# Causal masks of an attention kernel: matmuls of TensorE against a maximum and a minimum on VectorE

## The chip, the cores and the metric

One core of one Trainium2 chip. The metric is the device time of one execution in microseconds; the kernel before has a median of 3675.89 us over 3 runs (3674.2 to 3676.05).

## What is computed

The reference is a layer of three parts on x of shape (4, 1024, 256): half a mixture-of-experts block (8 experts, each token to one), an attention, and the expert block again. The change lies in the attention. For each of 4 batches and 16 heads (width 96 for queries and keys, 32 for values), three attentions share the queries:

```python
a1 = _attn(q, k1, v1, causal=True)    # keys from a latent
a2 = _attn(q, ks, vs, causal=False)   # 64 chosen tokens
a3 = _attn(q, kw, vw, causal=True)    # keys from x
out = g[:, 0] * a1 + g[:, 1] * a2 + g[:, 2] * a3
```

`_attn` scales the scores by 1/sqrt(96), sets those of later keys to the lowest float where it is causal, takes the softmax over the keys and multiplies by the values.

## The kernel before

The expert blocks, the latents and the choice of tokens come before and after; none of them is touched. `attention` works on groups of 4 heads (HG = 4): 4 batches x 4 groups make 16 turns of one loop on each engine (`Fori(0, B * G)`), behind a short prologue that does the projections and the maxima of the first head alone. A turn computes four heads of group n and, between them, the projections of group n+1.

Each head needs two passes over its scores. The first finds the maximum of each query's row: `maxima_piece` on TensorE (L1766) multiplies a tile of 128 queries by up to 512 keys into one of two buffers of psM; `maxima_piece` on VectorE (L1538) reduces that to one column of `parts`. There are 25 pieces for a head (`MAXIMA`, L1088): 12 for each causal attention (8 query tiles, one or two banks of 512 keys), of which 8 hold the diagonal, and one for the chosen keys. `merge` (L1549) joins them, TensorE transposes the result (L1857, MAXROW), ScalarE copies it and sends it by DMA into a row of the queries, so that the second pass subtracts it inside the matmul. The second pass has keys in rows: `scores` (L1787) multiplies 128 keys by up to 512 queries into a ring of three banks psS, ScalarE takes the exponential into `prob` (L1711), which is double-buffered by key tile p, and `values` (L1803) multiplies it by the values and a column of ones into psO (PV). VectorE copies psO out at the head's end (L1599).

On the diagonal tiles the causal mask is one more matmul that adds to what is in PSUM: in the first pass 32768 times the identity by a triangle of -65504 (L1784), in the second the same with the operands exchanged (L1799). Both have 128 columns. There are 8 key tiles or query tiles, two causal attentions and two passes, so 32 of them for each head.

The order is written out by a planner, `group_plan` (L1136), and all engines walk the same list: the units S (scores) and PV of a head in order, with MAX pieces of the next head, the projections (G), ROPE, JOIN, MIX, INVERT and OUT spread between them. PV of tile p comes behind all score units of tile p+1. TensorE may begin a MAX piece when the reduction two pieces before has counted `m_red`; a score unit when the exponential three units before has counted `exp_done`. One bank psG serves all projections; it is freed by ScalarE or by VectorE (`bank_free`). Each engine takes its work strictly in order, so a wait on VectorE holds everything that it has behind it.

The lines that the prediction follows are L1784, L1799 (masks), L1781 and L1775 (maxima on TensorE), L1795 to L1797 (scores), L1808 (PV), L1852 (the chosen product), L1546, L1543 and L1552 (reductions and merge), L1527 and L1513 (splits and turns), L1599, L1663 (the maxima's DMA), L1308 (the mask's load) and L1363 (store of the mix).

Of the kernel before, what the change touches and what calls it, by code (L numbers as in the profile page):

```python
# [17 lines left out]
F16 = mybir.dt.float16  # L18
I32 = mybir.dt.int32
# [4 lines left out]
P = 128  # L24
# [75 lines left out]
def constants():  # L100

    ident = np.eye(P, dtype=np.float32)
    upto = np.triu(np.ones((P, P), np.float32))
    inv = (1.0 / np.power(10000.0, np.arange(0, ROPE, 2) / ROPE)).astype(np.float32)
    angle = np.outer(np.arange(T, dtype=np.float32), inv)
    cos, sin = np.cos(angle), np.sin(angle)
    big = (32768.0 * ident).astype(np.float16)
    later = np.arange(P)[:, None] < np.arange(P)[None, :]
    hide = np.where(later, -65504.0, 0.0).astype(np.float16)
    return {  # L110
        "c_ident": ident,
        "c_upto": upto,
        "c_expert": np.tile(np.arange(E, dtype=np.float32), (P, GT)),
        "c_keep": np.tile(np.arange(KEEP, dtype=np.float32), (P, 1)),
        "c_cosT": np.tile(cos.T, (HG, 1)).astype(np.float32),
        "c_sinT": np.tile(sin.T, (HG, 1)).astype(np.float32),
        "c_cos": cos.astype(np.float32),
        "c_sin": sin.astype(np.float32),
        "c_shift": np.stack([np.stack([np.full((HG, T), SHIFT if r == k else 0.0, np.float16) for r in range(3)])
                             for k in range(3)]),  # L120
        "c_mask": np.concatenate([big, hide], axis=1),
    }
# [1070 lines left out]
def attention(nc, consts, s):  # L1193
# [7 lines left out]
    with ExitStack() as ctx:  # L1201
        def sb(n, shape, dt=F32):
            return ctx.enter_context(nc.sbuf_tensor("a_" + n, shape, dt))
# [8 lines left out]
        ident, mask = sb("ident", [P, P]), sb("mask", [P, 2, P], F16)  # L1212
# [20 lines left out]
        o_val, o_inv = sb("o_val", [P, 3, T]), sb("o_inv", [P, 3, T])  # L1233
        sums = sb("sums", [SR, P])
        mix, zero = sb("mix", [P, HL, T], F16), sb("zero", [P, 1])
# [8 lines left out]
        s_mm, exp_done, pv_mm = sem("s_mm"), sem("exp_done"), sem("pv_mm")  # L1244
        v_copied, o_out, o_moved = sem("v_copied"), sem("o_out"), sem("o_moved")
# [4 lines left out]
        CONSTS = 16 * (4 + 3)  # L1250
# [11 lines left out]
        NPV = HG * GT  # L1262
        SLOT_DMAS = 3 + 3 + 3 + 2
# [42 lines left out]
        def _(sp):  # L1306
            sp.dma_start(ident[:, :], consts["c_ident"]).then_inc(const_in, 16)
            sp.dma_start(mask[:, :, :], consts["c_mask"].rearrange("p (a q) -> p a q", a=2)).then_inc(const_in, 16)  # L1308
# [194 lines left out]
        def _(dve):  # L1503
# [34 lines left out]
            def maxima_piece(turns, before, n):  # L1538

                k, i, c = MAXIMA[n]  # L1540
                dve.wait_ge(m_mm, turns + (before + 1))
                if k == CHOSEN_KEYS:
                    ins = dve.tensor_reduce(maxima[:, 2 * GT:3 * GT], psM[:, before % 2, :].rearrange("p (i k) -> p i k", k=KEEP), AX, ALU.max)  # L1543
                else:
                    w = min((i + 1) * P - c * BANK, BANK)
                    ins = dve.tensor_reduce(parts[:, k, c, i:i + 1], psM[:, before % 2, 0:w], AX, ALU.max)  # L1546
                ins.then_inc(m_red, 1)
# [6 lines left out]

            def invert(n):

                dve.wait_ge(sums_in, n * 16 + 32)
                dve.wait_ge(gates_in, n * 16 + 16)
                steps = Steps(dve, inverted, n)
                steps.one(dve.reciprocal(sums[:, :], sums[:, :]))  # L1560
                dve.tensor_scalar(sums[:, :], sums[:, :], gates[:, 0:1], QSC, ALU.mult, ALU.mult).then_inc(inverse, 1)
# [20 lines left out]
            with dve.Fori(0, B * G) as n:  # L1582
                done = q = a = heads = 0
                for x in plan:
# [9 lines left out]
                    if x[0] == "OUT":  # L1594
                        j = x[1]
                        dve.wait_ge(pv_mm, n * NPV + (j + 1) * GT)

                        dve.wait_ge(o_moved, n * (64 * HG) + 64 * j)
                        dve.tensor_copy(o_raw[:, :], psO[:, :]).then_inc(o_out, 1)  # L1599
                    if x[0] == "INVERT":  # L1600
                        invert(n)
# [113 lines left out]
        def _(pe):  # L1715
# [50 lines left out]
            def maxima_piece(j, n, turns, before):  # L1766
# [10 lines left out]
                else:  # L1777
                    keys = (K1, KW)[k]
                    w = min((i + 1) * P - c * BANK, BANK)
                    diagonal = (i * P) // BANK == c  # L1780
                    last = pe.matmul(psM[:, buf, 0:w], Q[0:D, j, 0, i * P:(i + 1) * P],  # L1781
                                     keys[0:D, j, 0, c * BANK:c * BANK + w], start=True, stop=not diagonal)
                    if diagonal:
                        last = pe.matmul(psM[:, buf, w - P:w], mask[:, 0, :], mask[:, 1, :], start=False, stop=True)  # L1784
                last.then_inc(m_mm, 1)

            def scores(j, k, p, c, u):  # L1787
# [6 lines left out]
                diagonal = k != CHOSEN_KEYS and a == p * P  # L1794
                pe.matmul(out, keys[:, j, 0, tile], Q[:, j, 0, cols], start=True, stop=False)  # L1795
                pe.matmul(out, keys[0:D, j, 0, tile], Q[0:D, j, 1, cols], start=False, stop=False)  # L1796
                last = pe.matmul(out, keys[0:D, j, 1, tile], Q[0:D, j, 0, cols], start=False, stop=not diagonal)  # L1797
                if diagonal:
                    last = pe.matmul(psS[:, u % RING, a - c * BANK:a - c * BANK + P], mask[:, 1, :], mask[:, 0, :],  # L1799
                                     start=False, stop=True)  # L1800
                return last
# [32 lines left out]
            with pe.Fori(0, B * G) as n:  # L1834
                a = d = done = u = heads = 0
                for x in plan:
# [37 lines left out]
                    elif kind == "PV":  # L1874
# [5 lines left out]
                        pe.wait_ge(exp_done, n * NU + unit_of[(j, WINDOW_KEYS, p, HB - 1)] + 1)  # L1880
                        values(j, p).then_inc(pv_mm, 1)
# [121 lines left out]
```

## Time and profile before

| | |
|---|---|
| median of 3 runs | 3675.89 us |
| profiled execution, its own time | 3674.43 us |
| its span, first to last instruction | 3672.8 us |
| mean granted TensorE clock | 0.91 |
| TensorE, VectorE, ScalarE, GpSimd busy | 82%, 47%, 37%, 23% |
| instructions | 62275 |

Busy is the share of the span in which an engine has an instruction running; a matmul's row contains the time in which it drains, in which the next one already streams. PEld is the loading of weights, which may lie beside a matmul. "Idle before" names what ended an engine's idle time. Waits and semaphore instructions are not counted as busy. L12 is line 12 of the kernel.

### The profile page before, as it was taken

The numbers are of one execution on the slowest core, as the hardware profiler recorded it, in microseconds if no ns is written. First come the engines' busy times: TensorE is split into PE (matmuls) and PEld (weight loads), VectorE is DVE, ScalarE is ACT, GpSimd is POOL, SyncE is SP. The second block draws the span as 40 slices with busy tenths as digits, with TensorE's granted clock in tenths as the row PEclk, the third lists the DMA queues.
The fourth block names the chain that finished last, engine by engine and source line by source line (L and its number), as shares of the span: only waits on it lengthen the run. The fifth ranks groups of instructions, "written<-read, shape, count | busy, mean of one in ns | idle before, by whom it ended". The sixth has DMA issues, their size and how long they took to land. (4 is left out here: it accounts for less than half of the span.)

```text
span 3672.8 us, 62275 instructions
## 1 busy us (share of the span) xinstructions
PE 3017.1 (82%) x20067; PEld 1654.1 (45%) x20067; DVE 1725.5 (47%) x3482; ACT 1343.8 (37%) x2762; POOL 842.1 (23%) x684
## 2 busy tenths in 40 slices
PE   4797153389999999999999999999999999474992
PEld 4575133134444444444444444444444444263772
DVE  4454563144545545454454544444545445334444
ACT  1443230134444444444444444444444344202441
POOL 4001310322304213032131231421304213003004
PEclk9998575589999999999999999999999999775996
DMA  3433522133142231431313313133142231453333
GB/s 145 171 111 112 175 86 59 54 105 92 41 113 73 66 99 33 113 85 53 100 40 105 94 49 104 61 87 94 39 112 76 63 99 33 130 189 136 112 114 103
DMA packets 166440, 342.20 MB, mean 93 GB/s; under 512 B 39447, under 2 KB 104825, under 8 KB 159511
## 3 DMA queue, kind: packets, MB, share of 16 engines
q1 hardware_dynamic: 151292, 306.71, 27.7%
q0 software_dynamic: 8960, 27.23, 2.1%
q10 hardware_dynamic: 5915, 4.59, 0.4%
q8 instruction: 174, 2.85, 0.3%
q14 instruction: 99, 0.81, 0.1%
HBM read 183.75 MB, written 65.11 MB: 68 GB/s over the span
## 5 line engine op out<-in xcount | busy, mean ns | idle before, releaser
L1546 DVE TENSOR_REDUCE a_parts<-a_psM 128x1 f32<-128x512 f32 (+3 forms) x1560 | 822.4, 554 | 777.4 <-PE a_psM L1784 607.8
L1711 ACT ACTIVATE a_prob<-a_psS 128x512 f32<-128x512 f32 (+3 forms) x1536 | 737.0, 490 | 1034.8 <-PE a_psS L1799 776.3
L1808 PE MATMUL a_psO<-a_prob,a_V 128*64 128x512 f32 (+3 forms) x3072 | 626.2, 502 | 0.0
L1795 PE MATMUL a_psS<-a_Q,a_K 99*128 99x512 f16 (+3 forms) x768 | 255.8, 333 | 57.7 <-issue 46.3
L1781 PE MATMUL a_psM<-a_K,a_Q 96*128 96x512 f16 (+3 forms) x780 | 255.8, 335 | 45.4 <-DVE a_parts L1546 28.3
L1291 POOL TENSOR_TENSOR a_o_val<-a_o_val,a_o_inv 128x1024 f32<-128x1024 f32 x48 | 111.6, 2353 | 702.6 <-DMA a_o_inv<-s_inverses 702.6
L1808 PEld LDWEIGHTS a_psO<-a_prob,a_V 128*64 128x64 f32 x3072 | 183.1, 135 | 173.8 <-issue 122.2
L1795 PE MATMUL a_psS<-a_Q,a_KW 99*128 99x512 f16 (+3 forms) x768 | 258.1, 336 | 0.1
L1796 PE MATMUL a_psS<-a_Q,a_KW 96*128 96x512 f16 (+3 forms) x768 | 256.1, 333 | 0.0
L1796 PE MATMUL a_psS<-a_Q,a_K 96*128 96x512 f16 (+3 forms) x768 | 255.8, 333 | 0.0
L1781 PE MATMUL a_psM<-a_KW,a_Q 96*128 96x512 f16 (+3 forms) x780 | 249.7, 334 | 6.7 <-DVE a_parts L1546 6.2
L1797 PE MATMUL a_psS<-a_Q,a_K 96*128 96x512 f16 (+3 forms) x768 | 254.3, 331 | 0.0
L1797 PE MATMUL a_psS<-a_Q,a_KW 96*128 96x512 f16 (+3 forms) x768 | 253.3, 330 | 0.0
L1784 PE MATMUL a_psM<-a_mask 128*128 128x128 f16 x1040 | 234.4, 226 | 0.0
L1799 PE MATMUL a_psS<-a_mask 128*128 128x128 f16 x1024 | 226.7, 221 | 0.0
L1527 DVE SCALAR_TENSOR_TENSOR a_parts<-a_psG,a_cos 128x512 f32<-128x512 f32 (+1 forms) x170 | 101.4, 596 | 184.7 <-PE a_psG L1723 164.8
L1781 PEld LDWEIGHTS a_psM<-a_K,a_Q 96*128 96x128 f16 x780 | 76.7, 98 | 215.1 <-DVE a_parts L1546 130.1
L1781 PEld LDWEIGHTS a_psM<-a_KW,a_Q 96*128 96x128 f16 x780 | 71.3, 98 | 220.7 <-DVE a_parts L1546 123.2
L1723 PE MATMUL a_psG<-a_XB,a_W 128*128 128x512 f16 x612 | 155.6, 392 | 15.6 <-ACT a_max_rows L1661 7.3
L1470 POOL TENSOR_TENSOR a_VC<-a_CVs,a_zero 64x32 f32<-64x32 f32 x68 | 15.8, 232 | 610.2 <-ACT a_oc_raw L1655 610.2
L1455 POOL TENSOR_TENSOR a_parts<-a_parts 128x512 f32<-128x512 f32 (+1 forms) x85 | 91.7, 1079 | 223.4 <-DVE a_parts L1528 180.5
L1599 DVE COPY a_o_raw<-a_psO 128x1024 f32<-128x1024 f32 x64 | 78.0, 1220 | 130.5 <-PE a_psO L1808 130.5
(313 smaller groups left out, 4781.0 us busy)
## 6 DMA issues: line engine op xcount, KB each, us to landing
a_Q<-a_Qs SPq DMA_DIRECT2D x204, 128.0 KB, 2.8
a_KW<-a_Ws SPq DMA_DIRECT2D x204, 128.0 KB, 2.6
a_o_inv<-s_inverses SPq DMA_DIRECT2D x51, 512.0 KB
1w<-in_L_ffn_W SPq DMA_DIRECT2D x18, 1024.0 KB, 8.8
a_W<-s_wsplit SPq DMA_DIRECT2D x18, 1024.0 KB, 5.1
a_XB<-s_xt SPq DMA_DIRECT2D x18, 1024.0 KB, 7.7
2w<-in_L_ffn_W SPq DMA_DIRECT2D x18, 1024.0 KB, 8.8
a_K<-s_kr SPq DMA_DIRECT2D x68, 256.0 KB, 3.8
```

Of the source, the lines that this page charges most:

```text
L1291: engine.tensor_tensor(o_val[:, k, :], o_val[:, k, :], o_inv[:, k, :], ALU.mult).then_inc(weighed, 1)
L1527: dve.scalar_tensor_tensor(into[:, by_cos, :], half, scale, cos[:, c * BANK:c * BANK + n], ALU.mult, ALU.mult)
L1546: ins = dve.tensor_reduce(parts[:, k, c, i:i + 1], psM[:, before % 2, 0:w], AX, ALU.max)
L1711: act.activation(prob[:, pair % 2, k, at:end], tile, ACT.Exp, scale=EXP_SCALE).then_inc(exp_done, 1)
L1723: last = pe.matmul(out, l, r, start=(i == 0), stop=(i == len(terms) - 1))
L1781: last = pe.matmul(psM[:, buf, 0:w], Q[0:D, j, 0, i * P:(i + 1) * P], keys[0:D, j, 0, c * BANK:c * BANK + w], start=True, stop=not diagonal)
L1784: last = pe.matmul(psM[:, buf, w - P:w], mask[:, 0, :], mask[:, 1, :], start=False, stop=True)
L1795: pe.matmul(out, keys[:, j, 0, tile], Q[:, j, 0, cols], start=True, stop=False)
L1796: pe.matmul(out, keys[0:D, j, 0, tile], Q[0:D, j, 1, cols], start=False, stop=False)
L1797: last = pe.matmul(out, keys[0:D, j, 1, tile], Q[0:D, j, 0, cols], start=False, stop=not diagonal)
L1799: last = pe.matmul(psS[:, u % RING, a - c * BANK:a - c * BANK + P], mask[:, 1, :], mask[:, 0, :], start=False, stop=True)
L1808: last = pe.matmul(psO[64 * k:64 * k + 64, a:(c + 1) * BANK], V[:, k, j, p, :], prob[:, (j * GT + p) % 2, k, a:(c + 1) * BANK], start=(p = ...
```

## The change

TensorE's mask matmuls go, in both passes. In the first pass the diagonal pieces are reduced by an instruction that adds a triangle (0 or -3.0e38) from SBUF to the scores and takes the maximum in one go; it also writes its sums, as bf16, to a buffer that nobody reads. Its wait for TensorE is carried by a semaphore increment of its own ahead of it. In the second pass the unmasked exponentials are written, and then VectorE takes the minimum of the corner of 128 x 128 with 0 above the diagonal and 3.0e38 elsewhere, for both causal attentions in one instruction (`limit_corner`), once for each tile p; it stands in VectorE's order at the first score unit of tile p+1 (for p = 7 at the second unit of the chosen keys), and PV waits for it. The constants: two of fp32 (128x512 and 128x128) in place of one of fp16 (128x256). To make room, `mix` lies in the third plane of `o_inv`, and the inversion on VectorE waits for its store.

```diff
-        "c_mask": np.concatenate([big, hide], axis=1),
+        "c_hide": hide,
+        "c_limit": limit,
...
+        mix = o_inv[:, 2, :].bitcast(F16).rearrange("p (l t) -> p l t", l=HL)
...
+        limit_at = {("S", j, LATENT_KEYS, p + 1, ((p + 1) * P) // BANK) if p + 1 < GT else ("S", j, CHOSEN_KEYS, 0, HB - 1): (j, p)
+                    for j in range(HG) for p in range(GT)}
...
                 dve.wait_ge(m_mm, turns + (before + 1))
+                if k != CHOSEN_KEYS and (i * P) // BANK == c:
+                    dve.sem_inc(m_seen, 1)
...
-                    ins = dve.tensor_reduce(parts[:, k, c, i:i + 1], psM[:, before % 2, 0:w], AX, ALU.max)
+                    if (i * P) // BANK == c:
+                        ins = dve.tensor_tensor_reduce(unused[:, before % 2, 0:w], psM[:, before % 2, 0:w], hide[:, BANK - w:BANK], 1.0, -3.0e38,
+                                                       ALU.add, ALU.max, parts[:, k, c, i:i + 1])
+                    else:
+                        ins = dve.tensor_reduce(parts[:, k, c, i:i + 1], psM[:, before % 2, 0:w], AX, ALU.max)
...
+            def limit_corner(j, p, exponentials):
+
+                dve.wait_ge(exp_done, exponentials)
+                corner = prob[:, (j * GT + p) % 2, :, p * P:(p + 1) * P]
+                dve.tensor_tensor(corner, corner, limit[:, :].unsqueeze(1).broadcast_to([P, 2, P]), ALU.min).then_inc(limited, 1)
...
                 dve.wait_ge(gates_in, n * 16 + 16)
+                dve.wait_ge(mix_stored, n * 16)
...
+                    if x in limit_at:
+                        j, p = limit_at[x]
+                        limit_corner(j, p, n * NU + unit_of[(j, WINDOW_KEYS, p, (p * P) // BANK)] + 1)
...
-                                     keys[0:D, j, 0, c * BANK:c * BANK + w], start=True, stop=not diagonal)
-                    if diagonal:
-                        last = pe.matmul(psM[:, buf, w - P:w], mask[:, 0, :], mask[:, 1, :], start=False, stop=True)
+                                     keys[0:D, j, 0, c * BANK:c * BANK + w], start=True, stop=True)
...
-                last = pe.matmul(out, keys[0:D, j, 1, tile], Q[0:D, j, 0, cols], start=False, stop=not diagonal)
-                if diagonal:
-                    last = pe.matmul(psS[:, u % RING, a - c * BANK:a - c * BANK + P], mask[:, 1, :], mask[:, 0, :],
-                                     start=False, stop=True)
-                return last
+                return pe.matmul(out, keys[0:D, j, 1, tile], Q[0:D, j, 0, cols], start=False, stop=True)
...
                         pe.wait_ge(exp_done, n * NU + unit_of[(j, WINDOW_KEYS, p, HB - 1)] + 1)
+                        pe.wait_ge(limited, n * NPV + (j * GT + p + 1))
                         values(j, p).then_inc(pv_mm, 1)
```

## Rows read from the trace of the kernel before

**Rows 1.** The page, part 1: busy time and share of the span.

```profile
PE 3017.1 (82%) x20067; PEld 1654.1 (45%) x20067; DVE 1725.5 (47%) x3482; ACT 1343.8 (37%) x2762; POOL 842.1 (23%) x684
```

**Rows 2.** Windows (stretch: us; PE, PEld, DVE, ACT, POOL busy; PEclk, DMA, GB/s).

```profile
1964.30:2114.49 150.19, 142.47 (x936) 67.52 (x937) 73.86 (x137) 64.00 (x129) 38.25 (x30) 0.99 0.28 78
2110.50:2114.50 4.00, 0.58 (x5) 0.01 (x1) 0.33 (x1) 0.60 (x1) 0.79 (x2) 1.00 0.58 129
2114.50:2119.00 4.50, 4.50 (x19) 2.16 (x20) 0.86 (x3) 1.68 (x3) 0.00 (x0) 0.62 0.44 97
```

**Rows 3.** The page, part 5: the mask matmuls.

```profile
L1784 PE MATMUL a_psM<-a_mask 128*128 128x128 f16 x1040 | 234.4, 226 | 0.0
L1799 PE MATMUL a_psS<-a_mask 128*128 128x128 f16 x1024 | 226.7, 221 | 0.0
```

**Rows 4.** Timeline at the end of a turn's last head (start, us, what).

```profile
2104.49 0.22 PE L1784 MATMUL a_psM<-a_mask 128*128 128x128 f16 x1
...
2104.55 0.27 PE L1795 MATMUL a_psS<-a_Q,a_K 99*128 99x256 f16 x1
...
2104.75 0.69 DVE L1546 TENSOR_REDUCE a_parts<-a_psM 128x1 f32<-128x512 f32 x1 [0.70 <-PE a_psM L1784]
...
2105.38 0.69 DVE L1543 TENSOR_REDUCE a_maxima<-a_psM 128x8 f32<-128x512 f32 x1
...
2105.66 0.87 PE L1808 MATMUL a_psO<-a_prob,a_V 128*64 128x384 f32 x4
...
2106.10 0.19 DVE L1552 TENSOR_REDUCE a_maxima<-a_parts 128x16 f32<-128x32 f32 x1
...
2106.45 0.28 PE L1857 MATMUL a_psG<-a_ident,a_maxima 128*24 128x128 f32 x1
...
2106.57 0.22 PE L1795 MATMUL a_psS<-a_Q,a_K 99*128 99x128 f16 x1
...
2106.98 0.22 PE L1799 MATMUL a_psS<-a_mask 128*128 128x128 f16 x1
```

**Rows 5.** Waits of TensorE from 963.8 to 3014.5: total us, times, longest.

```profile
PE a_psM L1781 <- DVE a_parts L1546: 27.0, 56, 0.6
...
PE a_psM L1775 <- DVE a_parts L1546: 4.1, 13, 0.3
...
PE a_psG L1852 <- DVE a_Qs L1513: 6.9, 13, 0.5
...
PEld a_psM L1781 <- DVE a_parts L1546: 209.2, 335, 0.9
```

**Rows 6.** Timeline behind a value product: three maxima pieces.

```profile
2017.46 0.39 PE L1781 MATMUL a_psM<-a_KW,a_Q 96*128 96x512 f16 x1
...
2017.94 1.29 DVE L1546 TENSOR_REDUCE a_parts<-a_psM 128x1 f32<-128x512 f32 x2 [1.55 <-PE a_psM L1784]
...
2018.69 0.23 PE L1781 MATMUL a_psM<-a_K,a_Q 96*128 96x128 f16 x1 [0.57 <-DVE a_parts L1546]
```

**Rows 7.** Groups of VectorE's instructions, by form.

```profile
L1546 DVE TENSOR_REDUCE a_parts<-a_psM 128x1 f32<-128x512 f32 x576 | 388.2, 688 | 248.2 <-PE a_psM L1784 125.8 <-PE a_psM L1781 119.7
...
L1527 DVE SCALAR_TENSOR_TENSOR a_parts<-a_psG,a_cos 128x512 f32<-128x512 f32 x96 | 66.3, 690 | 111.4 <-PE a_psG L1723 111.4
...
L834 DVE TENSOR_TENSOR l_normed<-l_lat,l_ss 128x256 f32<-128x256 f32 x4 | 1.7, 418 | 0.0
...
L1027 DVE TENSOR_TENSOR_SCAN t_rank<-t_ones,t_chosen 4x1024 f32<-4x1024 f32 x1 | 2.3, 2278 | 0.0
...
L1025 DVE MATCH_VALUE_LOAD t_left<-t_best,t_left 4x8 f32 x7 | 0.6, 79 | 0.2
```

**Rows 8.** Timeline: the last value product and the copy behind it.

```profile
2109.08 0.38 PE L1808 MATMUL a_psO<-a_prob,a_V 128*64 128x128 f32 x2
...
2109.60 1.23 DVE L1599 COPY a_o_raw<-a_psO 128x1024 f32<-128x1024 f32 x1 [3.31 <-PE a_psO L1808]
```

**Rows 9.** Timeline of the sync queue: the mask's constant.

```profile
643.77 0.43 SPq L1308 DMA_DIRECT2D a_mask<-c_mask  x1
```

More of the change, by code:

```diff
@@ L18 @@
 F16 = mybir.dt.float16
+BF16 = mybir.dt.bfloat16
 I32 = mybir.dt.int32
@@ L106, in constants @@
     cos, sin = np.cos(angle), np.sin(angle)
-    big = (32768.0 * ident).astype(np.float16)
     later = np.arange(P)[:, None] < np.arange(P)[None, :]
-    hide = np.where(later, -65504.0, 0.0).astype(np.float16)
+    hide = np.concatenate([np.zeros((P, BANK - P)), np.where(later, -3.0e38, 0.0)], axis=1).astype(np.float32)
+    limit = np.where(later.T, 0.0, 3.0e38).astype(np.float32)
     return {
@@ L1211, in attention @@
         K99 = D + 3
-        ident, mask = sb("ident", [P, P]), sb("mask", [P, 2, P], F16)
+        ident, hide, limit = sb("ident", [P, P]), sb("hide", [P, BANK]), sb("limit", [P, P])
+        unused = sb("unused", [P, 2, BANK], BF16)
         cos, sin = sb("cos", [P, T]), sb("sin", [P, T])
@@ L1233, in attention @@
         o_val, o_inv = sb("o_val", [P, 3, T]), sb("o_inv", [P, 3, T])
+        mix = o_inv[:, 2, :].bitcast(F16).rearrange("p (l t) -> p l t", l=HL)
         sums = sb("sums", [SR, P])
-        mix, zero = sb("mix", [P, HL, T], F16), sb("zero", [P, 1])
+        zero = sb("zero", [P, 1])
         psS, psO = pb("psS", [P, RING, BANK]), pb("psO", [P, T])
@@ L1244, in attention @@
         s_mm, exp_done, pv_mm = sem("s_mm"), sem("exp_done"), sem("pv_mm")
+        limited, m_seen = sem("limited"), sem("m_seen")
         v_copied, o_out, o_moved = sem("v_copied"), sem("o_out"), sem("o_moved")
@@ L1249, in attention @@
         set_, set_sums, inverted = sem("set"), sem("set_sums"), sem("inverted")
-        CONSTS = 16 * (4 + 3)
+        CONSTS = 16 * (5 + 3)
         plan, first = group_plan(), first_plan()
@@ L1307, in _ @@
             sp.dma_start(ident[:, :], consts["c_ident"]).then_inc(const_in, 16)
-            sp.dma_start(mask[:, :, :], consts["c_mask"].rearrange("p (a q) -> p a q", a=2)).then_inc(const_in, 16)
+            sp.dma_start(hide[:, :], consts["c_hide"]).then_inc(const_in, 16)
+            sp.dma_start(limit[:, :], consts["c_limit"]).then_inc(const_in, 16)
             sp.dma_start(cos[:, :], consts["c_cosT"]).then_inc(const_in, 16)
@@ L1779, in maxima_piece @@
                     w = min((i + 1) * P - c * BANK, BANK)
-                    diagonal = (i * P) // BANK == c
                     last = pe.matmul(psM[:, buf, 0:w], Q[0:D, j, 0, i * P:(i + 1) * P],
-                                     keys[0:D, j, 0, c * BANK:c * BANK + w], start=True, stop=not diagonal)
-                    if diagonal:
-                        last = pe.matmul(psM[:, buf, w - P:w], mask[:, 0, :], mask[:, 1, :], start=False, stop=True)
+                                     keys[0:D, j, 0, c * BANK:c * BANK + w], start=True, stop=True)
                 last.then_inc(m_mm, 1)
@@ L1793, in scores @@
                 cols = slice(a, (c + 1) * BANK)
-                diagonal = k != CHOSEN_KEYS and a == p * P
                 pe.matmul(out, keys[:, j, 0, tile], Q[:, j, 0, cols], start=True, stop=False)
                 pe.matmul(out, keys[0:D, j, 0, tile], Q[0:D, j, 1, cols], start=False, stop=False)
-                last = pe.matmul(out, keys[0:D, j, 1, tile], Q[0:D, j, 0, cols], start=False, stop=not diagonal)
-                if diagonal:
-                    last = pe.matmul(psS[:, u % RING, a - c * BANK:a - c * BANK + P], mask[:, 1, :], mask[:, 0, :],
-                                     start=False, stop=True)
-                return last
+                return pe.matmul(out, keys[0:D, j, 1, tile], Q[0:D, j, 0, cols], start=False, stop=True)
             def values(j, p):
```

## The prediction, made before the change was run

> **What bounds the kernel now.** I read the page first: TensorE is busy for 82% of the span, VectorE for 47% [rows 1]. The share hides a cover: a matmul row contains the tail in which it drains, so TensorE's true occupancy has to be read from starts, not from durations. Next the windows. The attention's main loop runs 16 times, and one turn takes 150.19 us, with TensorE busy 142.47, VectorE 73.86, ScalarE 64.00 and GpSimd 38.25 [rows 2]. So in the two thirds of the span that the change touches, TensorE is the pacemaker, VectorE has half its time free, and the other two are far from mattering. The granted clock is 0.99 of full speed over the turn; it falls only behind the loop's edge: TensorE does almost nothing for 4 us, then runs at 0.62 on average over the next 4.5 [rows 2]. That is a price of the edge, which the change leaves alone.
>
> Then the waits of TensorE over 2050.7 us, 13.65 turns: 56 times, some 4 in each turn (5 with the 13 ahead of the chosen keys), it ran dry because the VectorE reduction had not yet freed one of psM's two buffers; 335 weight loads stood before that same semaphore while the array still had something to stream [rows 5]. So the two engines are coupled loosely now, with little slack in about 25 places of a turn.
>
> **What is removed.** The mask matmuls show 226 and 221 ns each and 461 us together, 2064 of them [rows 3]. That is not what they cost. At a head's end eight matmuls of 128 columns, two of them masks, start one behind the other: 2106.57 for the first, 2106.98 for the eighth, seven steps in 0.41 us, 0.058 us each; the mask at 2104.49 likewise holds the next start back by 0.06 [rows 4]. Their weight loads lie beside the streaming. Of the 2064, 16 stand before the loop. In the loop 16 turns x 4 heads x 32 = 2048, and 2048 x 0.058 = **118.8 us**, 7.4 in each turn, if TensorE is what the time waits for everywhere.
>
> **What is added on VectorE.** First the reductions that now add the triangle, 64 in each turn, of 128 to 512 columns (320 on average). The trace has no instruction that combines two tensors and reduces. From below: a two-operand instruction from PSUM and SBUF of 512 columns takes 690 ns against 688 for the reduction [rows 7], so nothing more; a gain is excluded, as it passes over the same elements. From above: the running scan takes 2278 ns for 1024 elements, twice the pitch of the others [rows 7], which would be 320 x 1.04 = 0.33 us more. Without bearing on these ends: the Trainium skill (VectorE: DVE Perf Modes, section Two Vector instructions with no wait between them) says that an operation which also writes out its accumulator is two instructions, the main one and an accumulator read; no row here shows it. The nearest small second instruction of the trace is the value load before a replace, 79 ns [rows 7]. I take full pitch plus 0.08, since a maximum is a reduction and reductions run at full pitch here, and keep both ends.
>
> Second, the wait now belongs to a semaphore increment ahead of each of them. An instruction with its own wait starts 0.04 us behind its matmul: the mask ends at 2104.71, the reduction starts at 2104.75 [rows 4]. Where the wait stands in front, as at the copy of psO, it is 2109.46 to 2109.60, 0.14 [rows 8]. So 0.10 more, bounds 0 and 0.15. Together **0.18 us** for each diagonal piece in the chain matmul, VectorE, next matmul, less the mask's 0.058 that was in that chain.
>
> Third, the limits: 32 in each turn, 128x256 with both operands in SBUF; 418 ns is shown for exactly this size [rows 7]: 13.4 us of VectorE in a turn. VectorE then has 73.9 + 13.4 + 64 x 0.08 = 92.4 us of work in a turn of some 147: 63%.
>
> **What of that reaches TensorE**, per turn:
> - The waits that are real today, 5 in a turn [rows 5]. The model is the three pieces behind a value product: start 2017.46, reduction 2017.94, the third matmul 2018.69 after 0.57 idle [rows 6]. The chain grows by 0.18 against the saving that I have credited, and half of these stretches hide a second mask, 0.03. 5 x 0.21 = 1.05 us, x16 = 17.
> - PV now waits for the limit. Each limit stands in VectorE's queue at the next score unit, and behind its wait for the exponentials stand the maxima pieces. For most products the exponentials are done before VectorE gets there, and four score units or a 1 us product of the step before cover the 0.42. Two places have no cover. In the last head of a turn the limit of p=5 falls between the reduction at 2104.75 and the chosen one at 2105.38; it would end about 2105.95, while its product starts at 2105.66, and the merge at 2106.10 and the transpose at 2106.45 follow later by as much [rows 4]: 0.45, once. PV3 has two diagonal reductions and the limit ahead of it: about 0.1 in each of four heads. 0.85, x16 = 14.
> - The slack places: 25 weight loads in a turn stand before a reduction's semaphore today, 4 to 5 run dry. A limit ahead, or two slow pieces, pushes some of the other 20 over. Bounds 0 and 20 x 0.3; I take 6 x 0.3 = 1.8, as there are 32 limits but most stand ahead of a wide score unit. x16 = 29. This is the term that I know least.
> - The general bank psG is held by VectorE for splits and turns; the chosen product waits for one of these once in a turn [rows 5]. 0.4, x16 = 6.
>
> Outside the loop: the first head's 16 diagonal pieces run back to back with the reductions, 16 x 0.15 = 2.4; one more constant is issued, 0.43 [rows 9], and is larger. 3 us. On the sync queue nothing else moves: the mix takes the third plane of o_inv, and VectorE's inversion waits for the store of the turn before, which is a whole turn old. The extra semaphore wait before PV on TensorE costs nothing: products with three waits start as promptly as those with one, and what releases them is the term above. GpSimd and ScalarE: nothing added; ScalarE gets its scores 0.058 earlier.
>
> **Sum**: -118.8 + 17 + 14 + 29 + 6 + 3 = about -50 us. The profiled execution took 3674.43 us with a span of 3672.8, 1.5 under the median of 3675.89; so 3624 for it and 3625 for the median.
>
> **Rivals.**
> 1. *The limits and slower reductions vanish in VectorE's free half.* For it: 63% load. Then only the terms of 17 and 3 remain: 3675.9 - 99 = 3577, at best 3560. Against it: two psM buffers hold only two pieces ahead.
> 2. *VectorE becomes the pacemaker: slower.* If the reduction with the triangle runs at the scan's pitch, each costs 0.33 more, 21 us in a turn; VectorE has 114 of 147 us, and in the first four fifths of a head, where the pieces stand, nearly all of the time. About half of the 21 would show: 10.6 - 3.1 = 7.5 in a turn, +120: 3795. It decides where each diagonal piece costs about 0.30 us more than before instead of 0.18: at half shown, 64 x 0.10 x 0.5 eats the 3.1 us that are left. Between the two lie times of 3680 to 3720. The Trainium skill (Vector Engine (DVE) Microarchitecture Reference, section Points that are easy to get wrong) warns that this kind of instruction with two non-bf16 SBUF sources runs at half throughput. Here one source is PSUM, and no row shows the case.
> 3. *Saving and waits cancel*, the slack places at 12 or more in a turn and PV waiting in all heads: 4.6 more on each turn would be too much, 3.1 gives nothing: 3676 +- 7.
> 4. *The masks were hidden, the change does nothing for TensorE.* Against: the starts one behind the other [rows 4]. Its time is rival 3's, and its chance is in it.
>
> **Chances.** The forecast (3590 to 3668) 0.57; rival 1 0.12; rival 2 0.19; rivals 3 and 4 0.12. A difference of 0.2%, 7 us, is about what a measurement of this kernel can tell from none. The forecast and rival 1 are faster: 0.68 with the rest of the edges; same 0.11; slower 0.21. The range takes in rival 1 and the near half of rival 2: 3575 to 3715.
>
> **What would show it.** Right: the turn near 147 us with TensorE busy near 136; L1784's and L1799's rows gone, 2064 matmuls fewer; the diagonal rows of 512 near 0.69 to 0.77; limits near 0.42; PE waiting on VectorE's reductions more often than 4 times in a turn, but under 12; a new wait of PV on the limits of some 0.3 to 0.5 in the last head of a turn. Wrong: diagonal rows of 512 above 1 us; VectorE above 75% of a turn; waits of PV on a limit in every step; or a granted clock under 0.97 over a turn, which would mean that the new gaps cost clock beside their own length.

## The result, and the profile after

Before 3675.05 us (3671.21 to 3676.05, four runs), after **3728.98 us** (3713.63 to 3737.39, four runs): ratio 1.0144, 95% interval 1.0106 to 1.0182. The change costs 54 us. The forecast was 3625, and 3715 was the end of its range: sign and range both failed. The profiled execution is the fastest of the four, 3713.63 with a span of 3712.0, 39 above that of before; what is read below in the trace has to explain 39.

The other 15 us are in three executions without a trace, and their clocks say where to look. They took 3722.76, 3735.19 and 3737.39 us at mean granted clocks of 0.907, 0.903 and 0.902; the profiled one had 0.908, and the profiled kernel before 0.910. The span times (1 - clock) is the full-speed time that the lower clock withheld, an estimate: 342 us for the fastest execution and 366 for the slowest, 24 to 25 apart, and their times are 24 apart (the rounding of the clock moves each estimate by up to 2). The kernel before comes to 331.

The page's part 1, and then one turn of the main loop in the columns of [rows 2]:

```profile
PE 2932.8 (79%) x18003; PEld 1516.7 (41%) x18003; DVE 1970.8 (53%) x5034; ACT 1334.6 (36%) x2762; POOL 854.5 (23%) x684
```

```profile
1958.30:2110.90 152.60, 138.24 (x819) 59.16 (x817) 90.76 (x237) 63.89 (x130) 39.26 (x30) 0.99 0.28 80
```

The 2064 masks are gone (20067 less 18003), and TensorE is busy 4.2 us less in a turn. But the turn takes 152.60 instead of 150.19: 2.4 x 16 turns is 39, so the loop holds all of the 39. TensorE is idle for 14.4 us of the turn where it was idle for 7.7. VectorE works 90.76 us, 59% of the turn; it is far from being the pacemaker, and the clock is still 0.99. So the time has gone into waits. TensorE's, from 958.3 to 3010.9 us, 13.45 turns:

```profile
PE a_psO L1824 <- DVE a_prob L1573: 71.4, 81, 3.6
PE a_psM L1804 <- DVE a_parts L1557: 49.0, 98, 0.7
...
PE a_psG L1868 <- DVE a_Qs L1521: 9.1, 14, 0.7
...
PE a_psM L1799 <- DVE a_parts L1560: 6.4, 13, 0.5
...
PE a_psM L1804 <- DVE a_parts L1560: 3.6, 10, 0.8
```

Against [rows 5], waits on the reductions went from 69 to 121, 5 to 9 in a turn, and from 2.3 to 4.4 us. New and larger is the first line: the value product (PV) waits for the limit 6 times in a turn, 5.3 us. The forecast had 0.85 us there. VectorE's groups by form tell the unit prices:

```profile
L1557 DVE CUSTOM_DVE_ANT_0 a_unused<-a_psM,a_hide 128x512 bf16<-128x512 f32 x260 | 177.5, 688 | 153.1 <-PE a_psM L1804 153.0
...
L1557 DVE DVE_READ_ACCUMULATOR2_ANT a_parts<- 128x1 f32 x1040 | 85.6, 82 | 0.0
```

The reduction with the triangle is 688 ns, to the nanosecond the plain one's [rows 7], with an accumulator read of 82 ns behind it. The limit's times, smallest, median and largest, are from the view of its line:

```profile
L1573 DVE TENSOR_TENSOR a_prob<-a_prob,a_limit x512: 411/421/2599, 765.9 to 3197.1; 128x256 f32<-128x256 f32 x171
```

Its median of 421 ns is near the 418 that I took from [rows 7]. Its maximum is six times that, and its mean, on the page, is 575 ns:

```profile
L1573 DVE TENSOR_TENSOR a_prob<-a_prob,a_limit 128x256 f32<-128x256 f32 x512 | 291.8, 575 | 116.6 <-ACT a_prob L1735 116.6
```

Both troubles stand together in the timeline near the end of a turn's first head:

```profile
2009.01 1.47 PE L1747 MATMUL a_psG<-a_XB,a_W 128*128 128x512 f16 x6
...
2010.51 0.60 ACT L1664 ACTIVATE a_Ws<-a_psG 128x512 f16<-128x512 f32 x1 [2.85 <-PE a_psG L1747]
...
2011.01 0.66 ACT L1735 ACTIVATE a_prob<-a_psS 128x256 f32<-128x256 f32 x2
2011.14 0.69 DVE L1521 SCALAR_TENSOR_TENSOR a_Ws<-a_psG,a_Ws 128x512 f16<-128x512 f32 x1 [2.03 <-ACT a_Ws L1664]
2011.75 0.18 DVE L1566 TENSOR_REDUCE a_maxima<-a_parts 128x16 f32<-128x32 f32 x1
2011.84 0.41 DVE L1573 TENSOR_TENSOR a_prob<-a_prob,a_limit 128x256 f32<-128x256 f32 x1
2012.31 0.20 PEld L1824 LDWEIGHTS a_psO<-a_prob,a_V 128*64 128x64 f32 x4 [1.45 <-DVE a_prob L1573]
2012.31 0.87 PE L1824 MATMUL a_psO<-a_prob,a_V 128*64 128x384 f32 x4 [1.17 <-DVE a_prob L1573]
...
2016.58 2.91 DVE L1573 TENSOR_TENSOR a_prob<-a_prob,a_limit 128x256 f32<-128x256 f32 x2
2016.66 5.04 POOL L1298 TENSOR_TENSOR a_o_val<-a_o_val,a_o_inv 128x1024 f32<-128x1024 f32 x2 [41.13 <-DMA a_o_inv<-s_inverses]
```

**Place in the queue.** The reader is to follow VectorE from 2011.14. It waits for ScalarE's copy of a projection (L1664), makes the split (L1521) and the merge (L1566), and only then the limit, which takes its normal 0.41. The copy waits for the projection's six matmuls, and these stand on TensorE just ahead of the scores. The product, ready otherwise, is held for 1.17 us. **Length.** At 2016.58 two limits have one row of 2.91; the first ends at about 2016.99, the second takes some 2.5 us, beside GpSimd's multiplication of two tensors in SBUF.

In that turn the six waits of PV are 1.17 and 1.40 in the first head, 0.50 and 1.05 in the second, 0.51 in the third and 0.38 in the last. The 0.50 and the 0.51 each follow a limit of 1.10 us that stands beside GpSimd's rope join.

In 2 of some 15 turns the two troubles meet in one place, and the clock goes too. The timeline, and two windows in the columns of [rows 2]:

```profile
2168.74 0.69 DVE L1521 SCALAR_TENSOR_TENSOR a_Ws<-a_psG,a_Ws 128x512 f16<-128x512 f32 x1 [3.72 <-ACT a_Ws L1664]
2169.32 4.83 POOL L1298 TENSOR_TENSOR a_o_val<-a_o_val,a_o_inv 128x1024 f32<-128x1024 f32 x2 [42.97 <-DMA a_o_inv<-s_inverses]
2169.34 5.09 DVE L1573 TENSOR_TENSOR a_prob<-a_prob,a_limit 128x256 f32<-128x256 f32 x2
...
2172.00 0.79 PE L1824 MATMUL a_psO<-a_prob,a_V 128*64 128x256 f32 x4 [3.58 <-DVE a_prob L1573]
```

```profile
2168.20:2172.20 4.00, 0.42 (x6) 0.23 (x5) 3.46 (x3) 0.84 (x3) 2.88 (x2) 1.00 0.02 8
2172.20:2176.20 4.00, 4.00 (x13) 1.28 (x9) 2.23 (x1) 1.18 (x2) 4.00 (x2) 0.57 0.00 0
```

The limit stands behind the late split and then beside the multiplication, the product waits 3.58 us, the longest wait of its row above, and behind 4 us in which TensorE was busy for 0.42 the granted clock is 0.57 on the mean of the next 4, most of them at its lower level of 1.2 GHz. The other of the two falls, behind 2936.81, follows a wait of 3.38 us at the same place. The kernel before has no such second fall in its loop.

### The profile page after: what moved, and what is told of

It reads as the page before. It is cut to its first block and busy times, and to the rows that moved or that the text cites. A ratio compares the mean times of both kernels' runs of the same rounds, so it can differ in the third digit from the quotient of the medians.

```text
span 3712.0 us, 61780 instructions
## 1 busy us (share of the span) xinstructions
PE 2932.8 (79%) x18003; PEld 1516.7 (41%) x18003; DVE 1970.8 (53%) x5034; ACT 1334.6 (36%) x2762; POOL 854.5 (23%) x684
## 5 line engine op out<-in xcount | busy, mean ns | idle before, releaser
L1557 DVE CUSTOM_DVE_ANT_0 a_unused<-a_psM,a_hide 128x128 bf16<-128x128 f32 (+3 forms) x1040 | 497.9, 486 | 544.0 <-PE a_psM L1804 542.0
L1824 PE MATMUL a_psO<-a_prob,a_V 128*64 128x512 f32 (+3 forms) x3072 | 608.5, 502 | 84.4 <-DVE a_prob L1573 84.4
L1560 DVE TENSOR_REDUCE a_parts<-a_psM 128x1 f32<-128x512 f32 x520 | 357.0, 687 | 118.8 <-PE a_psM L1804 113.3
L1573 DVE TENSOR_TENSOR a_prob<-a_prob,a_limit 128x256 f32<-128x256 f32 x512 | 291.8, 575 | 116.6 <-ACT a_prob L1735 116.6
L1824 PEld LDWEIGHTS a_psO<-a_prob,a_V 128*64 128x64 f32 x3072 | 170.5, 135 | 294.5 <-DVE a_prob L1573 144.5
L1298 POOL TENSOR_TENSOR a_o_val<-a_o_val,a_o_inv 128x1024 f32<-128x1024 f32 x48 | 114.3, 2406 | 707.6 <-DMA a_o_inv<-s_inverses 707.6
L1815 PEld LDWEIGHTS a_psS<-a_Q,a_K 99*128 99x128 f16 x768 | 76.2, 99 | 130.2 <-issue 87.5
```

Source lines behind the costliest of these rows:

```text
L1298: engine.tensor_tensor(o_val[:, k, :], o_val[:, k, :], o_inv[:, k, :], ALU.mult).then_inc(weighed, 1)
L1557: ins = dve.tensor_tensor_reduce(unused[:, before % 2, 0:w], psM[:, before % 2, 0:w], hide[:, BANK - w:BANK], 1.0, -3.0e38, ALU.add, ALU.m ...
L1573: dve.tensor_tensor(corner, corner, limit[:, :].unsqueeze(1).broadcast_to([P, 2, P]), ALU.min).then_inc(limited, 1)
L1824: last = pe.matmul(psO[64 * k:64 * k + 64, a:(c + 1) * BANK], V[:, k, j, p, :], prob[:, (j * GT + p) % 2, k, a:(c + 1) * BANK], start=(p = ...
```

## The experiments

Diffs are against the kernel after, unless another is named. A wait summary of an experiment is TensorE's, from 963 to 3150 us, unless said otherwise; that is 14 to 15 turns.

### The two halves by themselves, and without either mask

The theory at this point, L in the expectations: the first pass pays, and the limits cost more than their masks. Its rival F puts the loss in the first pass.

First pass as changed, the second with its mask matmul:

```
+                last = pe.matmul(out, keys[0:D, j, 1, tile], ..., stop=not diagonal)
+                if diagonal:
+                    last = pe.matmul(psS[...], mask[:, 1, :], mask[:, 0, :], start=False, stop=True)
...
-                        limit_corner(j, p, ...)
...
-                        pe.wait_ge(limited, n * NPV + (j * GT + p + 1))
```

> The first pass as in the changed kernel (triangle added on VectorE), the second pass with its mask matmuls as before, no limits. Theory L (the loss sits in the limits of the second pass): 1024 masks of 0.058 us go (-59), and TensorE's dry waits on the reductions go from 4 to about 8 in a turn at 0.49 us (+31): 3640 to 3660. Rival F (the loss sits in the first pass, custom instruction plus accumulator read plus a wait of its own): 3690 or more.

Measured 3645.4 us, ratio 0.9921 (0.9903 to 0.9940). As expected, and **faster than both kernels**.

The other half, the limits with the first pass as it was:

```
-                        ins = dve.tensor_tensor_reduce(unused[...], psM[...], hide[...], 1.0, -3.0e38, ALU.add, ALU.max, parts[...])
...
+                    if (i * P) // BANK == c:
+                        last = pe.matmul(psM[:, buf, w - P:w], mask[:, 0, :], mask[:, 1, :], start=False, stop=True)
```

> The first pass as before, the second pass with the limits on VectorE and no mask matmuls. Theory L: -59 for the masks, +84 for PV's waits on the limits that the changed kernel's trace shows, and some 30 to 50 for maxima pieces held behind the limits: 3725 to 3755. Rival F: 3640 to 3660.

Measured 3793.15, ratio 1.0317 (1.0297 to 1.0338): the sign as expected, the size 38 us above the end of the range. The halves don't add up either: -29 and +119 against +54 together. The limits are longer here than in the kernel after:

```profile
L1569 DVE TENSOR_TENSOR a_prob<-a_prob,a_limit 128x256 f32<-128x256 f32 x512 | 330.1, 650 | 116.8 <-ACT a_prob L1731 116.8
```

and the clock is lower. Windows in the columns of [rows 2], first of this kernel: 1500 us of the loop, and two stretches some 40 us behind the edge of a turn, whose first scores start at 2025.72. Then the kernel after, 1500 us:

```profile
1300.00:2800.00 1500.00, 1374.33 (x8304) 605.76 (x8302) 872.12 (x1619) 607.24 (x1231) 374.39 (x287) 0.96 0.27 75
2065.00:2069.00 4.00, 1.51 (x14) 0.86 (x13) 2.47 (x3) 0.94 (x3) 2.98 (x2) 1.00 0.02 8
2068.00:2080.00 12.00, 11.30 (x37) 4.27 (x39) 6.35 (x8) 4.04 (x7) 11.68 (x6) 0.57 0.00 0
```

```profile
1300.00:2800.00 1500.00, 1353.05 (x7961) 580.60 (x7959) 872.64 (x2295) 625.91 (x1272) 382.18 (x294) 0.98 0.28 78
```

A second fall of the clock inside the turn is what the prediction had named as a sign of new gaps. This kernel has it in every turn of the loop, the kernel after in 2 of 15. It comes at the place shown above: the product waits 2.49 us for a limit beside GpSimd's multiplication, TensorE is busy for 1.51 of 4 us, and then the clock falls. By the estimate of the section before, the lower clock withheld 386 to 403 us in the four executions of this kernel and 342 to 366 in those of the kernel after, 40 between the middles of the two. That is as much as the 38 us above the expectation and as the 36 by which the halves miss their sum. No experiment separated the clock from the longer limits (650 ns against 575), and why they are longer here stays open.

The change without the limits, which leaves out the causal mask of the second pass:

```
-                    if x in limit_at:
-                        j, p = limit_at[x]
-                        limit_corner(j, p, n * NU + unit_of[...] + 1)
...
-                        pe.wait_ge(limited, n * NPV + (j * GT + p + 1))
```

> The changed kernel without the limits: the causal mask of the second pass is left out. Theory L: the masks' 119 us less the first pass's added waits of some 30 to 45: 3590 to 3610. Rival F: 3650 or more.

Measured 3613.85, ratio 0.9834 (0.9817 to 0.9850), 4 us above the expectation and far from its rival. TensorE's largest wait on the reductions there is

```profile
PE a_psM L1801 <- DVE a_parts L1557: 43.6, 74, 0.7
```

Against the kernel after, the limits cost 115 us.

The same, and the first pass too with plain reductions and their own wait, so that nothing is left of masks:

```
-                        ins = dve.tensor_tensor_reduce(unused[...], psM[...], hide[...], ...)
+                    ins = dve.tensor_reduce(parts[:, k, c, i:i + 1], psM[:, before % 2, 0:w], AX, ALU.max)
```

> No masks and nothing in their place: both causal masks are left out, the diagonal pieces are plain reductions with their own wait. It prices the term that the prediction began with. If each mask costs TensorE its 0.058 us and TensorE is what the time waits for: 119 less than before, 3556. If a third of them lies in stretches that VectorE closes: 3590.

Measured 3597.04, ratio 0.9792 (0.9775 to 0.9808). The masks were worth **78 us and not 119**. TensorE's windows from 1300 to 2800, without masks and before:

```profile
1300.00:2800.00 1500.00, 1408.41 (x8334) 611.77 (x8330) 755.30 (x1409) 657.62 (x1336) 386.10 (x305) 0.98 0.30 84
1300.00:2800.00 1500.00, 1427.50 (x9352) 674.88 (x9351) 738.29 (x1370) 638.96 (x1289) 381.94 (x300) 0.98 0.28 78
```

With turns of 144.9 and 150.2 us, TensorE is idle for 8.8 us of a turn instead of 7.3: 25 of the missing 41 us have become idle time. The rest is not accounted for. TensorE's largest wait on the reductions is

```profile
PE a_psM L1795 <- DVE a_parts L1554: 33.5, 60, 0.7
```

Over the same stretch of the kernel before it was 28.9 us in as many waits. So TensorE still runs dry some four times in a turn behind the plain reduction, as in [rows 5], but the growth of this one wait is only 5 us. The gap to the kernel without limits, 3613.85 - 3597.04 = 17 us, is what the triangle, its accumulator read and its wait cost; the ranges of the two kernels' executions leave 9 to 24.

### What the limit costs: its second operand or its place

The limit replaced by an instruction of the same place and 256 numbers, with one source; the product waits for it as before. VectorE also waits for its previous one before each, which the change doesn't do; so do the other kernels with one source:

```
+                        dve.wait_ge(limited, n * NPV + (j * GT + p))
...
-                dve.tensor_tensor(corner, corner, limit[...]..., ALU.min).then_inc(limited, 1)
+                dve.tensor_reduce(scrap[:, :], corner, AX, ALU.min).then_inc(limited, 1)
```

> The limit is replaced by a reduction over the same 256 numbers of the exponentials, which reads one tensor and not two (the causal mask of the second pass is left out; place, wait and counting stay). Theory S (the limit's rows of 1.1 to 2.6 us come from its second tensor in SBUF meeting GpSimd's two-tensor instructions): every row of it near 0.42 us, mean 575 falls to under 430 ns, and the time falls by 25 to 50: 3680 to 3705. Rival Q (the time is lost by the limits' place in the queue, whatever their duration): mean under 430 or not, the time stays within 10 of the changed kernel, 3720 to 3735.

Measured 3690.79 (ten executions, 3678.87 to 3710.11), ratio 1.0049 (1.0032 to 1.0065), as expected. Its line, and TensorE's wait for it:

```profile
L1574 DVE TENSOR_REDUCE a_scrap<-a_prob x512: 403/415/422, 768.7 to 3170.3; 128x2 f32<-128x256 f32 x171
```

```profile
PE a_psO L1826 <- DVE a_scrap L1574: 56.2, 57, 1.4
```

No row is above 422 ns, where the minimum reached 2599. That takes 38 us off between the medians. But PV still waits, 57 times for 56.2 us, with no long limit left; what stands ahead in VectorE's queue is.

So the place: the limits of tiles 5, 6 and 7 right behind the product of the tile before, ahead of split, merge and maxima:

```
+        limit_at = {x if p not in (5, 6, 7) else ("PV", j, p - 1): (j, p) for x, (j, p) in limit_at.items()}
```

> The changed kernel with the limits of tiles 5, 6 and 7 put right behind PV of the tile before in VectorE's order, so that they stand ahead of the projection's split and of the merge and not behind them. Theory Q (about half of PV's waits come from the limit standing behind a split that itself waits for ScalarE, 1.2 to 1.4 us each, two or three in a turn): 3.0 to 3.5 us less in a turn, 3670 to 3690. Rival S alone (only the shared read of the second tensor matters, place does not): 3720 to 3740.

Measured 3671.19, ratio 0.9988 (0.9979 to 0.9998): 58 us less than the change, within the expectation. The waits:

```profile
PE a_psM L1805 <- DVE a_parts L1558: 57.8, 110, 1.1
...
PE a_psM L1805 <- DVE a_parts L1561: 16.9, 15, 1.7
PE a_psO L1825 <- DVE a_prob L1574: 15.2, 30, 0.5
```

PV's wait is down from 5.3 us in a turn to 1.0. The middle line is new: once a turn a maximum is 1.1 us late, since a stretched limit now stands ahead of it. Moving them also made the limits a little shorter, 548 ns on the mean against 575.

Tile 4 moved as well, with (4, 5, 6, 7) in the same line:

> As the run before with the limit of tile 4 moved too. Theory Q: PV4's waits of 0.66 us in two heads go, but the limit now stands ahead of two maxima pieces: within 10 us of the run before. If the maxima pieces are what hurts: 15 to 30 us slower than it.

Measured 3665.2, ratio 0.9969 (0.9957 to 0.9980), 6 us under the run before, as expected.

Both together, the place of the move of three and the instruction with one source:

> One-source reduction in place of the limit (the causal mask of the second pass is left out) and tiles 5 to 7 moved. Theories S and Q together, additive: 3691 less 40 to 50: 3640 to 3655. If the two are one and the same wait (the stretched rows are those that stand behind splits): 3670 to 3690.

Measured 3625.55, ratio 0.9857 (0.9841 to 0.9873), 14 us under the additive expectation. The waits of VectorE's late maximum and of PV on the limit have both left the head of the list; of TensorE on the reductions there is

```profile
PE a_psM L1807 <- DVE a_parts L1559: 52.7, 105, 0.7
```

This gives the sum for the 115 us: place 58 (kernel after to this move) to 65 (the same with one source), second operand 38 (in place) to 46 (moved), and 12 for 512 instructions of 412 ns, with their waits, that remain when both are gone (3625.55 - 3613.85). The two pairs are two ways through the same four medians, not the width of an error.

### Is it the length of the mean or of the few

One source again, but 405 numbers, so that each lasts what the limit lasts on the mean; against the kernel with one source:

```
-                dve.tensor_reduce(scrap[:, :], corner, AX, ALU.min).then_inc(limited, 1)
+                dve.tensor_reduce(scrap[:, 0:1], cos[:, 0:405], AX, ALU.min).then_inc(limited, 1)
```

> The limit replaced by a one-source reduction over 405 numbers of a table, which takes about 575 ns, the mean of the limit in the changed kernel (the causal mask of the second pass is left out). If only VectorE's time counts: the time of the changed kernel, 3720 to 3735. If it is the long rows, each met by work that waits behind it: nearer to the short one-source run, 3690 to 3705.

Measured 3716.52, ratio 1.0114 (1.0097 to 1.0131), between the two expectations and near the first. VectorE's form:

```profile
L1574 DVE TENSOR_REDUCE a_scrap<-a_cos 128x1 f32<-128x405 f32 x512 | 291.3, 569 | 126.5 <-ACT a_prob L1737 122.7
```

Busy 291.3 us where the limit has 291.8. So 26 of the 38 us come with the mean length alone; 12 are left to its being bunched in rows of up to 2.6 us, and since the intervals of this kernel and of the one after overlap, that rest is not told apart from nothing. By the estimate used above, the lower clock withheld 342 to 350 us in this kernel's executions and 342 to 366 in those of the kernel after, 8 between the middles: most of the 12 may be clock.

### Does GpSimd make the long rows

Of the 512 limits of the kernel after, 118 last over 470 ns. Each of them overlaps a GpSimd instruction on two tensors in SBUF (the rope's join 64, its subtraction and addition 29, the mix 25), and none without such an overlap is long. If so, shorter GpSimd instructions must shorten them. In the kernel with four moved limits, the mix and the join were cut into four pieces and the rope into two:

```
-                engine.tensor_tensor(o_val[:, k, :], o_val[:, k, :], o_inv[:, k, :], ALU.mult)
+                for t in range(0, T, T // 4):
+                    ins = op(dst[:, t:t + T // 4], a[:, t:t + T // 4], b(t), how)
```

> The kernel with limits 4 to 7 moved, and GpSimd's two-tensor instructions cut in pieces of 256 columns, four for the mix and the joins, two for the ropes. Theory S (a limit that meets one waits until it ends, 2.35 us at most): the longest limit falls from 2.6 to about 1.1 us, mean from 548 to about 470 ns, and the time by 20 to 35 from 3665: 3630 to 3645. Rival (what counts is the total time that GpSimd reads, which stays): no change, 3655 to 3675.

```profile
L1592 DVE TENSOR_TENSOR a_prob<-a_prob,a_limit x512: 412/420/1060, 773.0 to 3147.7; 128x256 f32<-128x256 f32 x171
```

The longest limit fell from 2582 ns to 1060 and the mean from 507 to 464, as it must if a limit waits out the GpSimd instruction beside it (739 ns for a piece of the mix): the meeting is shown. The time is not what the theory wanted: 3662.57, ratio 0.9964 (0.9952 to 0.9977), 3 us under the kernel whose instructions were cut, within its interval. The same cutting in the kernel after, limits in their own place:

> The changed kernel with GpSimd's instructions cut likewise and the limits where the change put them. Theory S: 20 to 38 less than 3729: 3690 to 3710. Rival: 3720 to 3735.

Measured 3725.77, ratio 1.0137 (1.0120 to 1.0153): the rival's. And a control, the kernel before with GpSimd cut:

> The kernel before with GpSimd's instructions cut in the same pieces, as a control: no two-tensor instruction of VectorE stands beside them in the loop, so nothing is expected, 3670 to 3680. If cutting alone pays (the repack starts earlier): 3655 to 3668.

Measured 3677.4, ratio 1.0004 (0.9995 to 1.0014): cutting costs nothing that can be told where no limit is there. Why it gains nothing where limits are is **open**, and with it how a shorter limit turns into time: here the limits got shorter by 75 ns on the mean (575 to 500, limits in their own place) and 3 us came of it, while the same instruction with one source gave 38. The first cut kernel has a wait that may have taken the gain,

```profile
PE a_psM L1823 <- DMA a_K<-s_kr: 14.3, 15, 1.4
```

against 9.6 us in as many waits without the cutting: the roped keys come later, since four pieces of the join take 690 ns each where the whole took 2125. That was not tested by itself.

### Two attempts at a better kernel

Limits for tiles 0 to 3, where they have cover, and mask matmuls for 4 to 7:

```
-                    for j in range(HG) for p in range(GT)}
+                    for j in range(HG) for p in range(4)}
+                diagonal = k != CHOSEN_KEYS and a == p * P and p >= 4
```

> First pass as changed; in the second pass limits on VectorE for tiles 0 to 3 only, where four score units cover them, mask matmuls for tiles 4 to 7. Theory (the loss sits in tiles 4 to 7): 3645 of the first-pass run, less 30 for 512 masks, plus 5 to 15 for stretched limits: 3620 to 3635. Rival (each limit costs alike, wherever it stands): half of the limits' 115 us on top, 3675 to 3695.

Measured 3670.23, ratio 0.9986 (0.9975 to 0.9997); the expectation failed by 35 us, and the rival's range by 5. No product waits, but

```profile
PE a_psM L1809 <- DVE a_parts L1565: 16.7, 15, 1.7
```

```profile
L1578 DVE TENSOR_TENSOR a_prob<-a_prob,a_limit 128x256 f32<-128x256 f32 x256 | 151.0, 590 | 25.0 <-ACT a_prob L1740 25.0
```

The early tiles meet GpSimd just as often (590 ns on the mean), and what is late is now a maximum. With the instruction of one source in the same 128 x 2 places:

> The run with limits for tiles 0 to 3 and mask matmuls for 4 to 7, a one-source reduction in place of the limits (the causal mask of the second pass is left out for tiles 0 to 3). If the cost of tiles 0 to 3 is the meeting with GpSimd: 3670 falls to 3625 to 3640, below the 3645 of the first-pass run. If it is their place and length: 3655 to 3670.

Measured 3636.89, ratio 0.9899 (0.9882 to 0.9915), as expected: 33 us less, and the first of the two waits is gone. It is the operand, then, that undid the mixed version.

Last, the minimum on the scores in PSUM ahead of the exponential, with one operand in SBUF, ScalarE waiting for it:

```
-                dve.wait_ge(exp_done, exponentials)
-                corner = prob[...]
+                dve.wait_ge(s_mm, n * NU + u + 1)
+                corner = psS[:, u % RING, corners[1]:corners[1] + P]
+                dve.tensor_tensor(corner, corner, limit[:, :], ALU.min).then_inc(limited, 1)
```

> The second-pass mask as a minimum on the scores in PSUM ahead of the exponential: 64 instructions of 128 columns in a turn with one operand in PSUM and one in SBUF, the exponential waits for them, PV no longer. If the meeting with GpSimd and PV's wait are the loss: rows of 0.28 us without long ones, and 3640 to 3665. Rival: VectorE now waits for each diagonal score unit in its order, which holds the maxima pieces behind it: 3700 or more.

Measured 3720.43, ratio 1.0126 (1.0109 to 1.0143): the rival. GpSimd no longer stretches it,

```profile
L1574 DVE TENSOR_TENSOR a_psS<-a_psS,a_limit 128x128 f32<-128x128 f32 x1024 | 292.8, 293 | 174.6 <-PE a_psS L1820 172.1
```

but there are twice as many, and each now stands between scores and exponential. The waits of all engines, over the whole span, give ScalarE's:

```profile
ACT a_prob L1738 <- DVE a_psS L1574: 1154.0, 723, 8.4
```

## Why the prediction was wrong

Step by step, against the sum of -50:

- **The masks, -118.8: mis-sized.** The step 0.058 was multiplied by all 2048, and the condition "if TensorE is what the time waits for everywhere" was written down and not applied. Measured -78. 25 of the missing 41 us became idle time of TensorE, which is what masks ahead of a wait would do; which waits took them up is shown for 5 us alone.
- **The first pass: right in price and size.** "Full pitch plus 0.08" is 688 and 82 ns. Of this the Trainium skill (VectorE: DVE Perf Modes, section Two Vector instructions with no wait between them) had said that the accumulator is read by an instruction of its own; the row of 82 ns agrees. The cost, 17 for the waits of today and a share of 29 for slack places pushed over, measured 17 (9 to 24 by the ranges). How it comes about fits only in part: between the two kernels without limits, without the triangle and with it, TensorE's largest wait on the reductions went from 60 times to 74 and its mean from 0.56 to 0.59 us, so there are more dry places, and not the 0.21 more on each that the term of 17 was made of. In the profile after, the waits on reductions have grown by 2.1 us in a turn, 33 us in all, against 46 in those two terms, but there the limits are in it too.
- **PV waits for the limit, 14: the step that failed.** It said that "for most products the exponentials are done before VectorE gets there" and that "two places have no cover". The one of 0.45 in the last head is there (0.38). But I looked at what covers the limit's own 0.42, and not at what stands ahead of it in VectorE's queue: splits, rope products and the merge, which wait for projections and for ScalarE's copies. Where these come late, the product now comes late with them, and a stretched limit adds to it: 5.3 us in a turn instead of 0.85, 85 in all instead of 14. Moving the limits gave back 58 to 65 us.
- **The limit at 418 ns, and "GpSimd and ScalarE: nothing added": failed.** The price came from four instructions beside which GpSimd had none. In the loop the mean is 575. With one source it is 414, and the time 38 to 46 us lower. The Trainium skill (SBUF — State Buffer, section Who interferes with whom) states just this: "A DVE instruction with two SBUF inputs contends with a GpSimd instruction that reads SBUF", that the shared port pair is an exclusive lock, and that on trn2 a tensor_reduce never contends. The three readings here agree: 2599 ns at most for the minimum, 1060 with GpSimd in pieces, 422 for the reduction. It was the rule that spoke against this change, and I did not weigh it.
- **The clock, left out: failed.** It was "a price of the edge, which the change leaves alone". The kernel after has a second fall in 2 of 15 turns, and by the estimate above its executions lost 342 to 366 us to the lower clock where the kernel before lost 331; between the middles that is 23 us. It is no more than a bound on the clock's part of the 54, since a low clock costs nothing while TensorE waits, and no term apart from the others: the falls shown come behind its longest waits for the limit.
- **psG held by VectorE, 6, and outside the loop, 3.** The wait on psG went from 6.9 us in 13.65 turns to 9.1 in 13.45, so about 3. Small, as said.
- **Rival 2** had the side right and the mechanism wrong. VectorE is at 59% of a turn, not the pacemaker, and the diagonal reductions have the plain pitch: 688 ns with one source in PSUM, not the scan's. The case of two sources in SBUF was not run. A rival with the right mechanism would have been: the limit inherits its queue's waits and GpSimd's lengths, at 0.9 us for each of six products in a turn.

The 54 us split by the medians into -78 (no masks at all), +17 (the triangle) and +115 (the limits). From the trace's waits the 39 us of the profiled execution come out near: -78 for the masks, +33 for the reductions' waits, +85 for PV's (5.3 x 16), +3: +43. This is a rough check, as the -78 already holds a little of the reductions' growth.

The version to keep is the first pass alone: 3645.4 us, 0.8% under the kernel before.

## What to carry to other kernels

Before a small instruction is put into a queue with a consumer waiting, read which waits stand ahead of it in that queue, not only whether its own input is ready and its own length is covered. Price an instruction from a row of a stretch in which the same other engines work. Where two halves of a change save the same kind of work, measure each by itself: here the first pass alone gained 29 us, and the limits alone lost 119.

## What the runs showed of the hardware

- A VectorE minimum with both operands in SBUF took 411 to 2599 ns for the same 256 numbers, by what GpSimd did beside it; the reduction of the same numbers 403 to 422.
- GpSimd's instruction on two tensors of 1024 columns took 2406 ns on the mean, and a quarter of one 739: pieces are dear, yet cost nothing in the kernel before (1.0004).
- The kernel with limits and mask matmuls in the first pass had the clock fall twice in a turn (0.57 over 12 us, 2068 to 2080), with a mean of 0.96 over the loop against 0.98 for the kernel after, and VectorE as busy in both (872 of 1500 us). Ahead of that fall, and of the two second falls of the kernel after, a limit stood beside GpSimd's multiplication and TensorE waited for it for 2.49, 3.58 and 3.38 us. What would keep the clock up there was not tried.
